# Layer norms around the second attention taken batch by batch, with the late quantized tiles placed between the chunks of the next feed-forward

### What does this kernel compute?

```python
# x: (4, 256, 256), ctx: (4, 256, 128)
x = x + L0_xattn(layernorm(x), ctx)        # 16 heads of 128
x = x + L0_ffn(layernorm(x))               # quantized feed-forward, below
x = x + L1_xattn(layernorm(x), ctx)        # attention from ctx alone, below
x = x + L1_ffn(layernorm(x))               # dense feed-forward, 256 -> 1024 -> 256, silu(gate) * up
x = x + L2_xattn(layernorm(x), ctx)        # 16 heads of 16, normalized queries and keys, two softmaxes
x = x + L2_ffn(layernorm(x))               # weights looked up in a table of 16
x = x + L3_xattn(ctx, layernorm(x))        # state-space scan over ctx (16 states), gated by silu(x)
x = x + L3_ffn(layernorm(x))               # feed-forward behind a Hadamard transform

def L0_ffn(x):       # q_act: blocks of 32 with a shared power of two, 3 fraction bits; q_w: 1 fraction bit
    gate = q_act(x) @ q_w(w_gate).T
    up = q_act(x) @ q_w(w_up).T
    return q_act(silu(gate) * up) @ q_w(w_down).T

def L1_xattn(logits, features):            # logits = layernorm(x), features = ctx
    energy = (features @ Wq.T + bq) @ (features @ Wk.T + bk).T
    return einsum("bln,bmn->blm", logits, softmax(energy))
```

### What was edited?

Layer norms 4 and 5 are split into two parts of two tiles (one batch) each: statistics, power, application and transposes go part by part, and the transposes of a part fill one PSUM bank. The applied layer norm 3 goes into a place of its own (xn_late), so the second half of x is scaled and rounded behind the additions of the first four quantized tiles instead of between them. The gate and up of tiles 4 and 5, which stood ahead of the dense feed-forward, now come behind its chunks 1 and 3, tiles 6 and 7 behind chunks 4 and 5, and the down projections follow later too. The decays of the last scan state go to another place (dA_last), and with it the three weight matrices of the dense feed-forward are loaded one by one as their places come free. Several PSUM banks of additions are changed. The steps of the keys move: none but steps 0 to 3 before the second half's chunks, steps 4 to 12 with the chunks, 13 to 18 behind them. The core of the diff (left out: the helpers that count the parts in the semaphores, and the same split in the layer norm functions of each engine, and the list of ScalarE behind layer norm 5, which follows those of the other two):

```diff
-        dA_last = u3
+        D0_BANK = [6, 6, 4, 5, 6, 7, 6, 7]
+        X1_BANK = [2, 3, 6, 7]
+        dA_last = regC[:, 0:2 * T].rearrange("p (c b l) -> p c b l", c=2, b=B)
+        xn_late = regC[:, 4608:4608 + TPH * DIM].rearrange("p (t d) -> p t d", t=TPH)
...
+        K_STEPS = [(4,), (5,), (6, 7), (8,), (9,), (10,), (11,), (12,)]
...
+            sp.wait_ge(du_done, 1)
+            sp.wait_ge(y_done, 1)
+            sp.dma_start(wf_g, a["wg1"]).then_inc(ld_f1, 16)
+            sp.wait_ge(dA_done, 2 * NST)
+            sp.dma_start(wf_u, a["wu1"]).then_inc(ld_f1, 16)
+            sp.wait_ge(ssm_use, 4 * (NST - 1) + 3)
+            sp.dma_start(wf_d, a["wd1"]).then_inc(ld_f1, 16)
             sp.wait_ge(scan_done, 2 * NST + 1)
-            for tile, name in ((wf_g, "wg1"), (wf_u, "wu1"), (wf_d, "wd1")):
-                sp.dma_start(tile, a[name]).then_inc(ld_f1, 16)
 
...
+            add_out(4 * H0 - 1, 3)
+            scan_sum(H0 - 2, 0)
             ln_pow(3)
-            scan_sum(H0 - 2, 0)
             in_units(0)
             scan_sum(H0 - 2, 1)
             for tt in range(1, TPH):
                 in_units(tt)
                 hidden(tt - 1)
             hidden(TPH - 1)
+            ln_pow(4, 0)
+            ln_pow(4, 1)
+            ln_pow(5, 0)
+            ln_pow(5, 1)
             dequantize(QX[1], rows(xq[1]), rows(x8), scx[1])
-            ln_pow(4)
-            ln_pow(5)
             scan_sum(H0 - 1, 0)
-            in_units(TPH)
             scan_sum(H0 - 1, 1)
-            hidden(TPH)
-            for tt in range(TPH + 1, NT):
+            for tt in range(TPH, NT):
                 in_units(tt)
                 hidden(tt)
             for n in range(6, 10):
...
             silu_pair(0)
-            ln_apply(3)
+            probs1_scaled(0)
+            silu_pair(1)
             weights_out(4)
             weights_out(5)
-            probs1_scaled(0)
-            for tt in range(1, TPH):
+            ln_apply(3)
+            probs1_scaled(1)
+            probs1_out(0)
+            for tt in range(2, TPH):
                 silu_pair(tt)
                 probs1_scaled(tt)
                 probs1_out(tt - 1)
-                if tt >= 2:
-                    hidden_out(tt - 2)
+                hidden_out(tt - 2)
             probs1_out(B - 1)
             hidden_out(TPH - 2)
             hidden_out(TPH - 1)
-            x_out(1)
-            ln_apply(4)
-            ln_out(4)
-            silu_pair(TPH)
-            ln_apply(5)
-            ln_out(5)
-            silu_pair(TPH + 1)
+            for part in range(2):
+                ln_apply(4, part)
+                ln_out(4, part)
+            for part in range(2):
+                ln_apply(5, part)
+                ln_out(5, part)
 
...
@@ -1419,46 +1458,42 @@
             x_scales(0)
             x_units(0)
             round_values(rows(xv), rows(x8))
-            layer_norm_stats(3)
             state_scan(NST - 2, 1)
             for b in range(B):
                 softmax1_sums(b)
             state_out(NST - 2, 0)
+            layer_norm_stats(3)
             ffn0_gated(0)
             state_out(NST - 2, 1, W_BANK)
             ffn0_gated(1)
             ffn0_round(0)
-            x_scales(1)
+            state_in(NST - 1, 0)
             ffn0_gated(2)
             ffn0_round(1)
-            x_units(1)
             ffn0_gated(3)
             ffn0_round(2)
             ffn0_add(0)
-            layer_norm_tiles(4, (0,))
-            state_in(NST - 1, 0)
+            ffn0_add(1)
+            layer_norm_stats(4, 0)
             ffn0_round(3)
+            ffn0_add(2)
+            layer_norm_tiles(4, (2,), 1)
+            ffn0_add(3)
+            link(layer_norm_tiles(4, (3,), 1))
+            layer_norm_mean(4, 1)
+            x_scales(1)
+            attend1_add(0)
+            layer_norm_stats(5, 0)
+            x_units(1)
             round_values(rows(xv), rows(x8))
-            ffn0_add(1)
-            layer_norm_tiles(4, (1,))
+            attend1_add(1)
+            layer_norm_stats(5, 1)
             state_in(NST - 1, 1)
-            ffn0_add(2)
-            layer_norm_tiles(4, (2,))
-            ffn0_add(3)
-            link(layer_norm_tiles(4, (3,)))
-            layer_norm_mean(4)
+            dve.wait_ge(ln_rstd, ln_count(5, 1))
             state_scan(NST - 1, 0)
             state_scan(NST - 1, 1)
-            attend1_add(0)
-            layer_norm_tiles(5, (0, 1))
-            attend1_add(1)
-            link(layer_norm_tiles(5, (2, 3)))
-            layer_norm_mean(5)
             state_out(NST - 1, 0)
-            ffn0_gated(4)
-            state_out(NST - 1, 1)
-            ffn0_round(4)
-            ffn0_gated(5)
+            state_out(NST - 1, 1, W_BANK)
 
 
@@ -1643,52 +1678,56 @@
                         ffn_add(f, hf, t)
 
             gate(0, 0, 0)
+            gate(0, 0, 1)
+            ffn0_gated(4)
+            gate(0, 0, 2)
+            ffn0_round(4)
+            gate(0, 0, 3)
+            ffn0_gated(5)
+            gate(0, 0, 4)
             ffn0_round(5)
-            gate(0, 0, 1)
+            ffn0_add(4)
             ffn0_gated(6)
-            gate(0, 0, 2)
-            ffn0_add(4)
+            gate(0, 0, 5)
             ffn0_round(6)
+            ffn0_add(5)
             ffn0_gated(7)
-            gate(0, 0, 3)
-            ffn0_add(5)
+            gate(0, 0, 6)
             ffn0_round(7)
-            gate(0, 0, 4)
             ffn0_add(6)
-            gate(0, 0, 5)
+            gate(0, 0, 7)
             ffn0_add(7)
             layer_norm_stats(6)
             dve.wait_ge(y_done, 2 * NST + 1)
             keys_step(0)
-            gate(0, 0, 6)
+            ffn_add(0, 0, 0)
             keys_step(1)
-            gate(0, 0, 7)
-            keys_step(2)
-            ffn_add(0, 0, 0)
+            ffn_add(0, 0, 1)
             attend1_add(2)
             attend1_add(3)
             layer_norm_stats(7)
+            keys_step(2)
+            ffn_add(0, 0, 2)
             keys_step(3)
-            ffn_add(0, 0, 1)
-            keys_step(4)
-            ffn_add(0, 0, 2)
-            keys_step(5)
             ffn_add(0, 0, 3)
             dve.wait_ge(df_add, TPH)
             layer_norm_stats(8)
-            keys_step(6)
             ones_of_odd_tiles()
             for c in range(FC):
                 gate(0, 1, c)
-                keys_step(7 + c)
-            keys_step(4 * B - 1)
+                for s in K_STEPS[c]:
+                    keys_step(s)
+            ffn_add(0, 1, 0)
             queries(0, 0)
-            keys_step(4 * B)
+            keys_step(13)
+            ffn_add(0, 1, 1)
+            keys_step(14)
             queries(0, 1)
-            for t in range(TPH):
-                ffn_add(0, 1, t)
-                if t == 0:
-                    queries(0, 2)
+            ffn_add(0, 1, 2)
+            keys_step(15)
+            queries(0, 2)
+            ffn_add(0, 1, 3)
+            keys_step(16)
 
             def stack_rest(b):
...
                 if n:
-                    pe.wait_ge(xnT_done, TRANSPOSED.index(n))
-                for t in range(TPH):
-                    pe.wait_ge(*xn_ready(n, t))
+                    pe.wait_ge(xnT_done, xnT_count(n, part) - 1)
+                tiles = ln_tiles(n, part)
+                for t in tiles:
+                    pe.wait_ge(*xn_ready(n, part, t))
                     for k in range(KD):
-                        last = pe.transpose(ln_bank(n, k)[:, t * P:(t + 1) * P], xn[:, t, k * P:(k + 1) * P], ident[:, :])
+                        to = ln_bank(n, k)[:, t * P:(t + 1) * P]
+                        if n in (4, 5):
+                            to = bank(0)[:, k * S + (t - tiles[0]) * P:k * S + (t - tiles[0] + 1) * P]
+                        last = pe.transpose(to, xn[:, t, k * P:(k + 1) * P], ident[:, :])
                 last.then_inc(ln_T, 1)
 
...
                         last = pe.transpose(bank(0).bitcast(BF16)[:, k * HALF + t * P:k * HALF + (t + 1) * P],
                                             xq[hf][:, t, k * P:(k + 1) * P], identb[:, :])
                 last.then_inc(xq_tr, 1)
 
+            SLOT_FROM_CHUNK = {8: 1, 9: 2, 10: 3, 11: 4, 12: 5, 15: 6}
+
             def ffn0_gate_up(tt):
                 pe.wait_ge(xqT_done, tt // TPH + 1)
                 for nb in range(2):
                     i = 2 * tt + nb
-                    if tt == NT - 2:
-                        pe.wait_ge(gated, 1 + nb)
-                    elif i == 2 * NT - 2:
-                        pe.wait_ge(gated, 3)
+                    if i in SLOT_FROM_CHUNK:
+                        pe.wait_ge(gated, SLOT_FROM_CHUNK[i])
                     elif i >= 2:
                         pe.wait_ge(h0_done, i - 1)
                     for w, to in ((wgT0, 2 + nb), (wuT0, 4 + nb)):
@@ -2166,25 +2204,24 @@
             ffn0_down(0)
             hidden_transpose(1)
             attention1_transpose(3)
+            broadcast_state(NST - 1, 1)
             ffn0_down(1)
```

(196 more changed lines are left out.)

105 lines of the change are left out of this document (49 added, 56 removed).

### Where does the old version spend its time?

The page is one execution under the profiler, slowest core; times in us unless marked ns, Lnnn a source line. Parts: engine busy times, 40 slices in busy tenths (PEclk is TensorE's granted clock), DMA queues, the critical chain, the costliest instruction groups (busy, mean ns, idle before and its releaser), DMA issues.

```text
span 1019.6 us, 13088 instructions
## 1 busy us (share of the span) xinstructions
PE 871.9 (86%) x4352; PEld 614.5 (60%) x4352; DVE 691.8 (68%) x1369; ACT 544.4 (53%) x1015; POOL 364.5 (36%) x233
## 2 busy tenths in 40 slices
PE   5796899999999999755699886858598899999998
PEld 3364687777877778523345633727487784545646
DVE  4248689999898998788556686756988972353311
ACT  2377677787777778952323461435587672112110
POOL 1211677887787887567341112000000000600000
PEclk8799899999999999977699997958699999999999
DMA  4003000010000000000502000000000001100000
GB/s 127 16 0 139 16 17 16 15 31 15 15 15 15 15 19 6 1 1 1 200 1 84 1 0 1 1 0 2 0 2 1 2 1 71 61 1 1 14 7 21
DMA packets 12924, 24.25 MB, mean 24 GB/s; under 512 B 4280, under 2 KB 8656, under 8 KB 11728
## 3 DMA queue, kind: packets, MB, share of 16 engines
q1 hardware_dynamic: 12448, 20.53, 6.1%
q10 hardware_dynamic: 432, 3.15, 0.8%
HBM read 22.63 MB, written 1.05 MB: 23 GB/s over the span
## 4 chain that ended last, share of the span: by engine, by line
PE 37%; DVE 12%; ACT 5%; issue 4%; POOL 2%; ACTq 0%; DVEq 0%; POOLq 0%
PE PS L2283 14%; PE PS L2295 7%; PE PS L2448 4%; DVE mxf L1707 2%; PE PS L2198 1%; PE PS L2218 1%; PE PS L2149 1%; PE PS L2235 1%; PE PS L1815 1%; PE PS L2432 1%; PE PS L2433 1%; PE PS L2412 1%; PE PS L2102 1%; PE PS L2142 1%; ACT regC L1043 1%
## 5 line engine op out<-in xcount | busy, mean ns | idle before, releaser
L468 POOL TENSOR_SCALAR veps<-mv 128x4 f32<-128x4 f32 x16 | 7.8, 485 | 382.9 <-DVE mv L1115 379.4
L509 POOL TENSOR_TENSOR X<-X,xn 128x512 f32<-128x512 f32 x62 | 104.6, 1687 | 69.7 <-ACT xn L735 69.1
L1219 DVE TENSOR_TENSOR_SCAN regB<-regB 128x1024 f32<-128x1024 f32 x32 | 82.1, 2569 | 0.2
L1199 DVE TENSOR_SCALAR_CACHE_REDUCE regA<-PS,nrq 128x256 bf16<-128x256 f32 x128 | 56.0, 475 | 37.7 <-PE PS L1890 35.9
L759 ACT ACTIVATE regA<-PS,nb,rq 128x256 f32<-128x256 f32 x128 | 72.2, 577 | 10.6 <-DVE regA L1199 9.8
L2448 PE MATMUL PS<-regA 128*128 128x128 f32 x512 | 74.0, 291 | 2.9 <-ACT regA L1058 2.7
L502 POOL TENSOR_TENSOR y<-y,regB 128x1024 f32<-128x1024 f32 x32 | 75.7, 2364 | 0.1
L1912 PE MATMUL PS<-regA 128*128 128x256 f32 x256 | 67.0, 384 | 7.3 <-DVE qss L1186 7.2
L2448 PEld LDWEIGHTS PS<-regA 128*128 128x128 f32 x512 | 67.5, 205 | 6.4 <-ACT regA L1058 5.3
L1921 PE MATMUL PS<-regA 128*128 128x256 f32 x256 | 66.6, 383 | 0.0
L1890 PE MATMUL PS<-regA 128*128 128x256 f32 x256 | 66.4, 382 | 0.0
(11 more groups left out here) (279 smaller groups left out, 2113.5 us busy)
## 6 DMA issues: line engine op xcount, KB each, us to landing
regA<-in_W SPq DMA_DIRECT2D x16, 384.0 KB, 3.1
regB<-in_wg SPq DMA_DIRECT2D x2, 1024.0 KB, 6.3
regB<-in_wu SPq DMA_DIRECT2D x2, 1024.0 KB, 8.3
X<-in_x SPq DMA_DIRECT2D x1, 1024.0 KB, 7.6
regC<-in_wg ACTq DMA_DIRECT2D x1, 1024.0 KB, 6.2
regC<-in_wu ACTq DMA_DIRECT2D x1, 1024.0 KB, 8.1
regC<-in_wd ACTq DMA_DIRECT2D x1, 1024.0 KB, 11.7
regB<-in_wd SPq DMA_DIRECT2D x1, 1024.0 KB, 8.9
```

Source lines behind the costliest of these rows:

```text
L509: pool.tensor_tensor(xt, xt, part, ALU.add).then_inc(x0_add, 1)
L1199: ins = dve.tensor_scalar(spill[:, i, q, :], bank(S_BANK + i)[:, q * S:(q + 1) * S], nrq[par][:, t:t + 1], None, ALU.mult, ALU.min, accum_ ...
L1219: dve.tensor_tensor_scan(v(hs), v(decays), v(dBu), 0.0, ALU.mult, ALU.add).then_inc(scan_done, 1)
```

### How fast was the old version?

| | us |
|---|---|
| time, median of 3 (lowest to highest) | 1023.35 (1017.09 to 1023.35) |
| the profiled execution's own time | 1021.45 |
| its span | 1019.6 |

### Did it help?

Change in run time: -1.4%.

The changed kernel takes 1006.56 us (median; 1006.1 to 1008.71), the kernel before beside it 1022.62 us (1017.09 to 1023.35). The ratio is 0.9859, 95% interval 0.9821 to 0.9896: 1.4% faster. The profiled spans are 1019.6 and 1004.3 us. TensorE is busy 86% of either.

What follows compares the result with a forecast made beforehand. TensorE was taken to be bound from 480 to 510 us by chains through the other engines, not its own work. The terms -7 - 12 + 5 + 2 gave -12 us, so 1011 us, 999 to 1023 in 8 of 10 cases.

Steps and rivals of the forecast that it cites:

- the two terms of the start: Before chunk 0 of the dense feed-forward: quantizing of x off VectorE's chain, -7 us, and a shorter way to chunk 0, -12.
- The quantizing of x leaves VectorE's chain: Between the first four tiles: scales (4.7 us) and scaling (3.4) leave, a state product of about 1.2 enters: -7 us.
- From the last early addition to chunk 0: Before the dense feed-forward: 32 us fall to an estimated 20, with only layer norm and attention in overlapping batches: -12 us.
- The weights' loads "should land in time": Ahead of the dense feed-forward: the earlier loads of its weights should land in time; no size of its own.
- Work moved between the chunks: Dense feed-forward: transposes of x and two gate/up tiles, about 5 us at full clock, move between the chunks: +5 us.
- The tail: Behind the last chunk: held-up VectorE subtraction and two more key steps, mostly covered by TensorE's down projections: +2 us.
- the tail gains nothing: Behind the last chunk: no gain, as the 7.1 us GpSimd product falls there and holds up a VectorE subtraction.
- The strongest way to the slower side: Norm chain, chunks and tail: idling, lower clock, stalls and key steps give 1036 us; slower had a chance of 0.12.
- carrying the low clock into the chunks: Norm chain into the chunks: with no filler left, TensorE idles and keeps its lower clock; no size of its own.
- stalls of the chunks by the late tiles: Dense feed-forward: the late tiles' quantization stalls the chunks after TensorE's idling; no size of its own.
- 20 us more in the tail: Behind the last chunk, in the slower case: the key steps put 20 us onto the tail.
- less 19: Before the chunks, in the slower case: the start's gain of 19 us, said to be eaten.

### Why was the prediction right, and where its terms were off?

It said 1011 us in 999 to 1023 and most probably over 1% faster; measured are 1006.6 us and 1.4%. The main cause of the gain is the shorter way from the fourth early addition (the last of the first four quantized tiles added to x) to chunk 0 of the dense feed-forward: 32.0 us before, 15.0 after, in a span that is 15.3 us shorter. With the late tiles alone put back in front of chunk 0 the kernel took 1021.4 us, which is the time before the change. That the total came so near is in part luck: the two terms of the start were off by +2.7 and -5.0 us, which cancel in part, and one behind them came out in size for another reason than was given.

**The quantizing of x leaves VectorE's chain: -7 said, about -4 measured.** The additions moved by 4.3 us, and with the quantizing put back between the tiles the kernel took 1010.5 us, 4.0 more. The mis-sized step was to take the full 8 us as chain. Part of them was waiting inside operations that ran beside a GpSimd product: one on 32 numbers per partition took 1.83 us (0.18 elsewhere), the scaling 2.93 (1.19 in its new place). And without the quantizing the chain turned to GpSimd's products (2.2 and 1.9 us), TensorE's transposes and its gate/up, on which VectorE waited 2.2 us. Taking work off a chain gains until the next chain appears.

**From the last early addition to chunk 0: -12 said, -17.0 measured.** The forecast named two reasons, the gating of tile 5 that stood behind layer norm 5 and the overlap of the batches, and estimated 20 us for what is left; 15.0 are left. It had left out two things, 3.8 and 1.8 us. From the addition to the application of the norm that waits for it, the way went from 7.2 to 3.0 us (-4.2): two of GpSimd's small steps had taken 2.11 us each beside VectorE's scans, and take 0.23 with the scans behind them (-3.8). From there to the end of the statistics of layer norm 5 it went from 14.3 to 6.1 us (-8.1). Read from the traces, 4.6 of this are the first batch's attention and its addition, which now run ahead of the second batch's norm or beside it (474.53 to 477.40); 1.7 are that two tiles instead of four are applied, transposed and copied; 1.8 are the clock, since the second batch's attention takes 1.99 us at 1.00 instead of 3.72 at 0.50. From there to chunk 0 it went from 10.6 to 5.9 (-4.6): this last part is the one that held the late tiles' gating. With the two batches in step the kernel took 1016.3 us, 9.8 more; about 3 us of this go with a low clock that had begun ahead of the edit. The place of the scans was not undone in a run.

**The parts do not add.** Put back one at a time they cost 14.9, 9.8 and 4.0 us, 28.7 together, for a gain of 16; and the late tiles moved in the kernel before, with nothing else (and at a closer spacing than in the changed kernel), made it 13.0 us slower (1034.8). This fits parts that clear the same way, which stays blocked as long as one of them stands in it. It is not shown that these three are the whole gain: the loads of the weights, the place of the scans, the PSUM banks and the steps of the keys changed too, and none of them was undone by itself.

**The weights' loads "should land in time": not quite.** The third matrix is sent off at 483.66, behind the last product that reads its place, lands 4.8 us later (in the trace at 488.4), and TensorE waits 1.5 us for it.

**Work moved between the chunks: +5 said, +4.1 measured.** The way through the first half's chunks takes 78.6 instead of 74.4 us, but not for the reason given. The forecast added TensorE's work for the transposes of x and two gate/up tiles, about 5 us. TensorE is busy 68.0 us there instead of 67.3, because 4.9 us of the keys' projections and transposes left the stretch (7.6 us before, 2.7 after). What grew is its idle time, from 7.1 to 10.5 us; the longest waits are for GpSimd's products of the late tiles (2.4 us in total) and for VectorE's steps of the keys (2.0). The size is luck.

**The tail: +2 said, +3.6 measured, and its mechanism half wrong.** That TensorE's down projections cover the held-up subtraction was right: with the GpSimd product delayed in the changed kernel, VectorE's last addition of the feed-forward came only 0.5 us earlier. (The time rose by 8.9 us even so, to 1015.4, as the product then held up the next subtraction of the same kind, for 7.5 us in the open.) What the forecast missed, with its "the tail gains nothing", is that the same stall was dearer before: it stood among the chunks and TensorE idled 8.2 us there. With the product alone delayed in the kernel before, the time fell from 1021.8 to 1011.6 us. So the change hid about 6 us, and gave back more than that: two more steps of the keys (4.4 and 4.5 us) and a later start of the queries stand behind the last gating, from which the scores are now 50.8 us away instead of 37.0, while the chunks take 46.0 instead of 56.2. This last split is read from the traces; the steps were not moved in a run.

**The strongest way to the slower side** was TensorE idling through the norm chain and carrying the low clock into the chunks, stalls of the chunks by the late tiles, and 20 us more in the tail: 1036 us. Its prices do not give that sum: 1023 less 19 and plus 20 is 1024, and the other 12 us had no price. The low clock cost little. It stood at 0.50 from 485 to 491.5, for chunk 0 (5.40 us instead of about 3.5), and was back at 1.00 for chunk 1. The key steps did lengthen the way behind the last gating, by 13.8 us, but the chunks in front of it got 10.2 shorter. The stalls of the chunks came where only the tiles were moved, in the kernel before: the first half's chunks took 92.3 us instead of 74.4, and the kernel 1034.8.

### What carries over to other kernels?

When a serial chain through four engines has to be crossed, look for everything that stands in it: another stage's gating, a scan that blocks the small steps, a whole-tensor step that could go by halves, and clear them together. One alone may gain nothing or lose. A long GpSimd product is best put where VectorE only has operations that read PSUM, or where another engine is the slower one anyway: its place was worth 10 us in the kernel before, more than half of what this whole rearrangement brought, and a wrong place cost 9 in the changed kernel. Whether a better place would help the changed kernel was not measured. Undo the parts of a large change one at a time before believing a sum of its parts.

### What did the runs show of the hardware?

A VectorE subtraction with both inputs in SBUF did not finish beside a GpSimd product: it took 7.51 us (615.73 to 623.24) beside one of 7.12 us (615.57 to 622.69), 0.68 us where the product was elsewhere, and 7.49 us when the product was moved onto the next one of its kind. It works the other way too: GpSimd steps of 0.23 us took 2.11 each beside VectorE's two scans (4.44 us together), each until about the end of one scan. An addition that reads PSUM took 0.42 us in the middle of such a product, as it does elsewhere; the next operation, on 8 numbers per partition in SBUF, was held for 2.66 us, to the product's end. A VectorE operation with a single tensor input of 32 numbers per partition took 1.83 us instead of 0.18, until a GpSimd product of 1.91 us ended (455.90 and 455.86). The Trainium skill, page "SBUF — State Buffer", section "SBUF: two separate sides", says that VectorE and GpSimd share a pair of ports as an exclusive lock for the whole instruction, taken by a VectorE operation with two SBUF inputs or in a two-port mode, and that the loser blocks fully. The trace agrees for two inputs, with these numbers; whether the operation with one input ran in such a mode it does not show.

TensorE's granted clock, as rows show it: in the kernel before it was 1.00 at 482, TensorE idled for 4.5 us until 485.7, and it was 0.50 from 483.5 to 497. With the batches in step it was 1.00 from 485 to 491.5, across 4.1 us of idling that ended at 491.8, and 0.50 behind them; an earlier gap of 4.2 us found it at 0.50 already. In the changed kernel gaps of 0.6 to 1.6 us between short pieces left it at 1.00 from 471.5 to 485; at 485 it fell to 0.50, behind a gap of 1.8 us, with 1.5 us busy from 480 to 485. What decides between these cases the traces do not show.
